# Four-layer graph network on one core: two bias/mask additions leave TensorE, an identity from VectorE, an earlier flag, and a new step order

## The edit

- `z1` loses its product with the unit matrix. GpSimd adds the mask to the rectified scores instead (`rmask1`, 512 elements per partition and graph), and `e1` on VectorE waits for that.
- `wo2` loses its two products with ones. VectorE adds the bias in a step of its own (`y2a`), and `y2b` does what `y2` did, from SBUF.
- The unit matrix, `lift` and an index are built by VectorE (with one small product) instead of GpSimd's `affine_select`.
- The weight preparation is cut into four steps that lie in the order between those of the graphs.
- The flag is computed after the last `eq1` by VectorE and one TensorE product; `partition_all_reduce` on GpSimd goes.
- The norms of layers two and three of the last three graphs go from GpSimd to VectorE.
- The order is laid out anew: the plan of every engine has other places, the adjacency buffers go from 3 to 5, those of `eq1` from 8 to 7, and the loads become three separate steps.

```diff
-    "sync": [("load", -56), ("aside", 7895), ("store", 10433)],
-    "tensor": [("proj0", 1186), ("s2_rows", 1340), ("pT0", 2529), ("agg0", 2749), ("xT1", 3690), ("tT", 3889),
-        ("z1", 4295), ("xw1", 4349), ("pT1", 4786), ("agg1", 5197), ("xT2", 5478), ("qk2", 5727), ("sc2", 5782),
-        ("v2", 5934), ("pT2b0", 6343), ("pT2b1", 6348), ("pT2a0", 6436), ("pT2a1", 6537), ("rs_rows", 6821),
-        ("agg2", 7245), ("wo2", 7425), ("xT3", 8669), ("hg3", 9273), ("agg3", 9729)],
...
-    "gpsimd": [("neg2", 2516), ("var0", 3047), ("rsq0", 3076), ("norm0", 3161), ("var1", 5308), ("rsq1", 5402),
-        ("norm1", 5418), ("rs_rep", 6513), ("var2", 7567), ("rsq2", 7597), ("norm2", 7605), ("var3", 9837),
-        ("rsq3", 10043), ("norm3", 10457)],
+    "sync": [("ld_xT", 6707), ("ld_adj", 7906), ("ld_w", 8043), ("ld_x", 8602), ("aside", 16291), ("store", 19013)],
+    "tensor": [("proj0", 8774), ("s2_rows", 9402), ("prep_a", 11038), ("pT0", 11053), ("prep_c", 11151),
+        ("agg0", 11161), ("prep_d", 11846), ("prep_b", 12046), ("xT1", 12143), ("tT", 12198), ("z1", 12448),
+        ("xw1", 12450), ("pT1", 12863), ("flag", 13095), ("agg1", 13150), ("xT2", 13535), ("qk2", 13667),
+        ("sc2", 13818), ("pT2b0", 14335), ("pT2a0", 14520), ("pT2a1", 14582), ("rs_rows", 15014), ("v2", 15091),
+        ("pT2b1", 15180), ("agg2", 15365), ("wo2", 15578), ("xT3", 16401), ("hg3", 16731), ("agg3", 17296)],
...
+    "gpsimd": [("var0", 11545), ("rsq0", 11592), ("norm0", 12023), ("neg2", 12065), ("rmask1", 12520),
+        ("var1", 13324), ("rsq1", 13342), ("norm1", 13471), ("rs_rep", 14753), ("var2", 16029), ("rsq2", 16104),
+        ("norm2", 16213), ("var3", 18121), ("rsq3", 18145), ("norm3", 18673)],
...
-    "adj": 3, "x": 3, "xT0": 2, "neg0": 3, "neg1": 3, "neg2": 6, "eq1": 8, "xw0": 3, "s2row": 2, "p0": 2, "p0T": 2,
+    "adj": 5, "x": 3, "xT0": 2, "neg0": 3, "neg1": 3, "neg2": 6, "eq1": 7, "xw0": 3, "s2row": 2, "p0": 2, "p0T": 2,
...
+AT_END = 3
+GRAPHS = {
+    **{step: (0, 1) for step in ("ld_w", "prep_a", "prep_b", "prep_c", "prep_d",
+                                 "c_prep_a", "c_prep_b", "c_prep_c", "c_prep_d")},
+    **{step: (-1, 0) for step in ("flag_a", "flag", "flag_b")},
+    **{step: (0, -AT_END) for step in ("norm2", "norm3")},
+    **{step: (-AT_END, 0) for step in ("end_norm2", "end_norm3")},
+}
...
-            def load(n):
+            def ld_adj(n):
                 if n >= RING["adj"]:
                     sp.wait_ge(sem("masks_ready"), n - RING["adj"] + 1)
                     sp.wait_ge(sem("eq1_ready"), n - RING["adj"] + 1)
+                    sp.wait_ge(sem("neg1_ready"), n - RING["adj"] + 1)
                 sp.dma_start(adj_in(n), adj_v[n]).then_inc(sem(f"adj_loaded{n % RING['adj']}"), 16)
...
+            def ld_w(n):
+                sp.wait_ge(sem("rows_zeroed"), 1)
+                for dst, src in weight_loads:
+                    sp.dma_start(dst, src).then_inc(sem("weights_loaded"), 16)
 
...
             def setup():
+                pe.wait_ge(sem("index_step"), 5)
+                pe.matmul(ps[:, 3, 0:P], index[0:1, :], ones_row[:, :], start=True, stop=True)\
+                    .then_inc(sem("setup_pe"), 1)
                 pe.wait_ge(sem("w0_loaded"), 16)
...
-            def setup_later():
+            def prep_a(n):
+                pe.wait_ge(sem("weights_ready"), 1)
                 pe.wait_ge(sem("consts_ready"), 2)
-                pe.wait_ge(sem("lift_ready"), 1)
                 pe.wait_ge(sem("weights_loaded"), WEIGHTS_LOADED)
-                pe.wait_ge(sem("weights_ready"), 1)
                 pe.matmul(ps[:, 0, 0:P], l1_w[:, W1L], lift[:, :], start=True, stop=True)
                 pe.matmul(ps[:, 0, P:2 * P], l3_w[:, WLT], lift[:, :], start=True, stop=True)\
-                    .then_inc(sem("setup_pe"), 1)
+                    .then_inc(sem("prep_ps"), 1)
+
...
+            def prep_c(n):
+                pe.wait_ge(sem("prep_sb"), 1)
+                pe.wait_ge(sem("rows_zeroed"), 2)
...
+            def prep_d(n):
+                pe.wait_ge(sem("prep_sb"), 2)
                 pe.matmul(ps[:, 0, 0:P], l1_part[:, 0, :], g_part[:, :], start=True, stop=False)
...
+            def flag(n):
+                o = bank("flag", n)
+                bank_free(pe, "flag", n)
+                pe.wait_ge(sem("excess_ready"), 2)
+                pe.matmul(o[0:1, 0:1], excess[:, :], xw0_all[:, 0, 0, D + 2:D + 3], start=True, stop=True)\
+                    .then_inc(sem("excess_ps"), 1)
...
             def z1(n):
                 o = bank("z1", n)
                 bank_free(pe, "z1", n)
-                pe.wait_ge(sem("masks_ready"), n + 1)
-                pe.matmul(o, ident_bf[:, :], neg1(n).rearrange("p t n -> p (t n)"), start=True, stop=False)
                 pe.wait_ge(sem("tT_sb"), n + 1)
                 for k in range(T):
                     last = pe.matmul(o[:, k * N:(k + 1) * N], tT(n)[:, k * P:(k + 1) * P], xT1(n),
-                                     start=False, stop=(k == T - 1))
+                                     start=True, stop=True)
                 last.then_inc(sem("z_ps"), 1)
...
             def wo2(n):
-                if n == 0:
-                    pe.wait_ge(sem("split_step"), 8)
                 o = bank("wo2", n)
                 bank_free(pe, "wo2", n)
                 pe.wait_ge(sem("onT_sb"), n + 1)
                 for k in range(T):
-                    pe.matmul(o[:, k * D:(k + 1) * D], onT(n)[:, k * P:(k + 1) * P], l2_w[:, WO],
-                              start=True, stop=False)
-                    last = pe.matmul(o[:, k * D:(k + 1) * D], ones_bf[:, :], bo_parts[:, :],
-                                     start=False, stop=True)
+                    last = pe.matmul(o[:, k * D:(k + 1) * D], onT(n)[:, k * P:(k + 1) * P], l2_w[:, WO],
+                                     start=True, stop=True)
                 last.then_inc(sem("wo_ps"), 1)
...
-                if n == 0:
-                    setup_later()
...
-                nc.vector.memset(ax_row[:, :], 0.0)
-                nc.vector.memset(minus_half[:, :], -0.5)
-                nc.vector.memset(ones_bf[:, :], 1.0).then_inc(sem("dve_setup"), 1)
+
...
+                    last = nc.vector.memset(index[:, k:k + 1], float(k))
+                last.then_inc(sem("index_step"), 1)
+                nc.vector.memset(ones_row[:, :], 1.0)
+                for k, size in enumerate((8, 16, 32, 64)):
+                    dve.wait_ge(sem("index_step"), k + 1)
+                    last = nc.vector.tensor_scalar(index[:, size:2 * size], index[:, 0:size], float(size), None, ALU.add)
+                    last.then_inc(sem("index_step"), 1)
...
-                nc.vector.memset(last_row[0:1, P - 1:P], 1.0)
+                dve.wait_ge(sem("setup_pe"), 1)
+                nc.vector.tensor_tensor(ident[:, :], index[:, :], ps[:, 3, 0:P], ALU.is_equal)\
+                    .then_inc(sem("consts_ready"), 1)
                 dve.wait_ge(sem("consts_ready"), 1)
-                nc.vector.tensor_copy(ident_bf[:, :], ident[:, :]).then_inc(sem("consts_ready"), 1)
-
-            def setup_biases():
-
-                dve.wait_ge(sem("weights_loaded"), WEIGHTS_LOADED)
-                rest = p2_all[:, RING["p2"] - 1, 0, 0:2, 0:D]
-                low = [low_parts[:, k, :] for k in range(3)]
-                done(nc.vector.tensor_copy(low[0], bo_row[:, :]), "split_step", 1)
-                done(nc.vector.tensor_tensor(rest[:, 0, :], bo_row[:, :], low[0], ALU.subtract), "split_step", 2)
...
             def masks(n):
                 dve.wait_ge(sem(f"adj_loaded{n % RING['adj']}"), 16 * (n // RING["adj"]) + 16)
                 free(dve, "neg0", n, "neg2_ready")
-                nc.vector.tensor_scalar(neg0(n), adj_in(n), 0.0, NEG_INF, ALU.is_equal, ALU.mult)
-                free(dve, "neg1", n, "z_ps")
+                nc.vector.tensor_scalar(neg0(n), adj_in(n), 0.0, NEG_INF, ALU.is_equal, ALU.mult)\
+                    .then_inc(sem("masks_ready"), 1)
+
+            def neg1_(n):
+                dve.wait_ge(sem(f"adj_loaded{n % RING['adj']}"), 16 * (n // RING["adj"]) + 16)
+                free(dve, "neg1", n, "rmask_ready")
                 nc.vector.tensor_scalar(neg1(n), adj_in(n), 0.0, NEG_L1 / SLOPE, ALU.is_le, ALU.mult)\
-                    .then_inc(sem("masks_ready"), 1)
+                    .then_inc(sem("neg1_ready"), 1)
...
             def e1(n):
-                dve.wait_ge(sem("relu_ready"), n + 1)
+                dve.wait_ge(sem("rmask_ready"), n + 1)
...
-            def y2(n):
+            def y2a(n):
                 dve.wait_ge(sem("wo_ps"), n + 1)
                 free(dve, "y", n, "x3_ready")
                 o = bank("wo2", n)[:, 0:T * D].rearrange("p (t d) -> p t d", t=T)
-                nc.vector.scalar_tensor_tensor(out=y_t[2](n), in0=o, scalar=0.0, in1=x2(n)[:, :, 0:D], op0=ALU.max, op1=ALU.add)\
-                    .then_inc(sem("y2_ready"), 1)
```

(123 more changed lines are left out.)

74 lines of the change are left out of this document (32 added, 42 removed), and 17 rows, old and new, of the table PLAN.

## What the kernel has to compute

```python
def gat0(h, adj, W, a):              # attention by a sum of two terms
    Wh = h @ W
    e = leaky_relu((Wh @ a1)[:, :, None] + (Wh @ a2)[:, None, :], 0.2)
    return softmax(where(adj == 0, -inf, e)) @ Wh

def gat1(feat, adj, ...):            # bilinear attention
    h = feat @ W
    logits = swap(h @ a_1) + h @ a_2 + (h @ a_12) @ swap(h)
    e = where(adj > 0, leaky_relu(logits, 0.2), -9e15)
    return elu(feat @ W_1 + (softmax(e) @ feat) @ W_2)

def mha2(x, adj, ...):               # 4 heads, mask adj or diagonal
    out = softmax(where(adj | eye, q @ k.T * scale, min)) @ v
    return relu(out @ Wo + bo)

def rel3(node, adj, ...):            # relation 1 by the loop weights; relations 2..40 only where adj holds such values
    return relu(sum over r of (adj == r) @ ((xW + b_r) * sigmoid(xW Wg + bg_r)))

for layer in (gat0, gat1, mha2, rel3):
    x = layernorm(x + layer(x, adj))
```

## The kernel as it stood

| | before |
|---|---|
| time, median of three | 519.46 us |
| time of the profiled execution | 518.74 us |
| span of the profile | 516.9 us |
| TensorE (PE) busy | 478.7 us, 93% of the span |
| ScalarE (ACT) busy | 425.1 us, 82% |
| VectorE (DVE) busy | 397.7 us, 77% |
| GpSimd (POOL) busy | 317.7 us, 61% |
| mean granted TensorE clock | 0.984 of full speed |
| 260 to 460 us: PE / ACT / DVE / POOL busy of 200 us | 200.0 / 180.8 / 165.3 / 137.6 us |
| 0 to 60 us: PE busy | 38.5 us |
| 480 to 517 us: PE busy | 20.7 us |
| `neg2` on GpSimd, 512 elements of bf16 per partition | 1161 ns a graph |
| `y2` on VectorE, 256 elements per partition | 415 ns a graph |

### Profiler output for the unedited kernel

The page is one execution under the profiler, slowest core; times in us unless marked ns, Lnnn a source line. Parts: engine busy times, 40 slices in busy tenths (PEclk is TensorE's granted clock), DMA queues, the critical chain, the costliest instruction groups (busy, mean ns, idle before and its releaser), DMA issues. The chain is left out here.

```text
span 516.9 us, 14050 instructions
## 1 busy us (share of the span) xinstructions
PE 478.7 (93%) x3964; PEld 411.4 (80%) x3964; DVE 397.7 (77%) x1558; ACT 425.1 (82%) x1261; POOL 317.7 (61%) x717
## 2 busy tenths in 40 slices
PE   3767899999999999999999999999999999999880
PEld 2556788888888898888888888888888888888660
DVE  3486788889888888889888888888987888766540
ACT  2444999989988888999898888898998988898740
POOL 3054456566766766666666676766676676664562
PEclk9988999999999999999999999999999999999996
DMA  6121101122122211222122221122212200000111
GB/s 188 30 83 41 42 13 53 53 63 61 55 63 62 62 44 37 58 63 63 52 64 62 63 58 31 49 63 62 63 52 64 62 23 22 22 22 22 32 32 30
DMA packets 40220, 26.92 MB, mean 52 GB/s; under 512 B 2641, under 2 KB 39889, under 8 KB 40146
## 3 DMA queue, kind: packets, MB, share of 16 engines
q1 hardware_dynamic: 40146, 26.03, 17.4%
HBM read 17.63 MB, written 8.39 MB: 50 GB/s over the span
## 5 line engine op out<-in xcount | busy, mean ns | idle before, releaser
L744 ACT ACTIVATE p<-p,nmax 128x256 f32<-128x256 f32 x256 | 126.6, 498 | 0.4 <-DVE nmax L941 0.4
L1140 POOL TENSOR_SCALAR x<-y,minus_mean,rstd 128x128 f32<-128x128 f32 x256 | 114.7, 458 | 17.7 <-issue 15.9
L1122 POOL TENSOR_TENSOR rstd<-ve,minus_half 128x2 f32<-128x2 f32 x128 | 101.9, 796 | 0.0
L941 DVE CUSTOM_DVE_ANT_0 p<-ps,neg 128x256 f32<-128x256 f32 x256 | 92.7, 419 | 6.6 <-PE ps L520 6.6
L1115 POOL TENSOR_SCALAR ve<-stats 128x2 f32<-128x2 f32 x128 | 24.7, 193 | 110.8 <-DVE stats L854 105.6
L753 ACT COPY p2T<-ps 128x512 f32<-128x512 f32 x128 | 75.0, 595 | 0.0
L531 PE MATMUL ps<-ident,p 128*128 128x128 f32 x512 | 71.7, 273 | 1.5 <-ACT p L744 1.5
L531 PEld LDWEIGHTS ps<-ident,p 128*128 128x128 f32 x512 | 57.4, 141 | 3.2 <-DVE nmax L941 1.4
L977 DVE SCALAR_TENSOR_TENSOR y<-ps,x 128x256 f32<-128x256 f32 x32 | 13.7, 427 | 56.6 <-PE ps L576 56.6
L854 DVE BATCH_NORM_STATS2 stats<-y 128x6 f32<-128x256 f32 x128 | 53.2, 415 | 2.3
L662 ACT COPY xT<-ps 128x256 f32<-128x256 f32 x96 | 36.6, 382 | 17.6 <-PE ps L400 17.1
(11 more groups left out here) (134 smaller groups left out, 1232.3 us busy)
## 6 DMA issues: line engine op xcount, KB each, us to landing
adj_in<-in_adj_dram SPq DMA_DIRECT2D x32, 256.0 KB, 3.0
xT<-in_xT_dram SPq DMA_DIRECT2D x32, 128.0 KB, 2.8
x_in<-in_x_dram SPq DMA_DIRECT2D x32, 128.0 KB, 3.0
x_aside<-x SPq DMA_DIRECT2D x32, 128.0 KB, 2.2
out_dram<-x SPq DMA_DIRECT2D x32, 128.0 KB, 1.8
l_w<-in_l_w_dram SPq DMA_DIRECT2D x1, 257.0 KB
l_w<-in_l_w_dram SPq DMA_DIRECT2D x1, 256.0 KB
first_w<-in_first_w_dram SPq DMA_DIRECT2D x1, 129.0 KB, 2.2
```

What stands on the lines that cost most here:

```text
L744: last = nc.scalar.activation(p2(n)[:, k, a, :], p2(n)[:, k, a, :], ACT.Exp, bias=nmax2(n)[:, k, a:a + 1], scale=-1.0, accum_out=sum2(n)[: ...
L941: last = nc.vector.tensor_tensor_reduce(p2(n)[:, k, a, :], bank("sc2", n, a)[:, k * N:(k + 1) * N], neg2(n)[:, k, :], -1.0, HIGHEST, ALU.a ...
L1122: nc.gpsimd.tensor_tensor(rstd[layer](n), ve[layer](n), minus_half[:, :], ALU.pow)\
L1140: last = nc.gpsimd.tensor_scalar(dst[:, k, 0:D], y_t[layer](n)[:, k, :], minus_mean[layer](n)[:, k:k + 1], rstd[layer](n)[:, k:k + 1], ALU ...
```

## Measured

Faster: a run takes 4.3% less time than it did.

The changed kernel takes 497.48 us (median of four, 495.95 to 498.53) beside 519.60 us of the kernel before in the same session: a ratio of 0.9573, with a 95% interval of 0.9543 to 0.9602. It is 22.1 us faster. The span of its profile is 495.0 us.

A forecast was written before the change was run, and what follows sets the result against it. The prediction took TensorE to set the pace in the steady state. From 519.5 us it took 11 us for the products, 7 for the start and 5 for the end: 496.5 us, predicted as 497 us, from 486 to 510 us.

The forecast's parts named there:

- TensorE sets the pace: Steady state: TensorE is always busy at 14.43 us a graph; ScalarE at 13.3 stays below the new 14.1 us.
- Products: 0.35 us a graph, 11 us in all: TensorE's stream: mask product 0.22 us, two bias products 0.11 us and a little for weights; 11 us saved over 32 graphs.
- the multiplication by 32: The 0.35 us saved on TensorE per graph was counted for all 32 graphs, giving 11 us.
- Start: 7 us, from the unit matrix on VectorE and from the preparation between the graphs: At the start: TensorE's 3.90 us matrix wait and weights holding everything up to 18.65 us; 7 us gained.
- End: 4 us for the flag and 1 us for the norms: At the end: 4 us from the flag's reduction, which started only at 514.50 us, and 1 us from last norms on VectorE.
- The strongest way to the other side: GpSimd's in-order queue: every graph waits for the mask addition, 37 us added against 23 saved, about 533 us; slower: 0.05.

## Afterwards

### Why the prediction was right

The forecast was 497 us, from 486 to 510, and the time was 497.5 us. The sign and the size held; of its three terms the products were put too high, and the start was put too low and in part down to the wrong thing.

**The main cause, outright.** Three parts of the change carry most of the 22.1 us, each found by undoing it alone in the changed kernel: the weight preparation spread between the graphs' steps (in one piece: 504.9 us, 7.4 us more), the three bf16 products taken off TensorE (put back: 504.8 us, 7.3 us more), and the early flag without `partition_all_reduce` (at the end again: 501.1 us, 3.7 us more). That is 18.4 us, a sum of single steps back and not a partition. The remaining 3.7 us are a net of gains and losses that were not taken apart: the first score row comes 3.3 us earlier (6.8 against 10.1 us), the end after the last residual is 1.3 us shorter even with the late reduction (10.3 against 11.6 us), the period is 0.05 us shorter with all products in both, and the drain is 4.4 us longer.

**TensorE sets the pace.** Said, and right. A period of one graph was 14.43 us, is 14.00 us, and is 14.38 us with the products back, at TensorE busy for 249 to 250 of 250 us in each case. ScalarE, at 13.3 us of work a graph, did not become the limit.

**Products: 0.35 us a graph, 11 us in all.** The price of a graph was near: 0.38 us, of which the mask product is 0.21 us and the two bias products 0.17 us rather than 0.11. The step that failed is the multiplication by 32: with the three products put back, the profiled kernel is only 6.6 us longer, 7.3 us by the medians. Between the ninth and the last graph's entry there are 23 periods, 8.7 us. In the fill the changed kernel is 2.3 us slower than with the products back, and in the drain no faster (80.1 and 80.2 us). Why is only partly known. 1.7 us of the 2.3 us arise between the second and the third graph, before the first mask addition on GpSimd, where the same eight products hold up TensorE for 1.33 us in the changed kernel and for 0.89 us in the other. The granted clock of TensorE between 20 and 40 us, and again between 460 and 480 us, is 0.91 of full speed in the changed kernel and 1.00 with the products back, which is worth at most 1.8 us each time. So the speed of TensorE in these stretches may account for much of the missing part; what the added steps on GpSimd and VectorE cost in the fill stays open.

**Start: 7 us, from the unit matrix on VectorE and from the preparation between the graphs.** The preparation alone is worth the whole of it, 7.4 us; yet not because the weights come earlier (the last one's copy starts at 18.75 us, against 18.65 us before), but because the second graph's score row no longer queues behind them (8.8 us in place of 17.2 us). Part of that price may be clock: with the preparation in one piece the granted clock was 0.83 from 20 to 50 us, against 0.94, and the same products kept TensorE busy 3.9 us longer. The unit matrix on VectorE adds nothing to the rest of the change: with it made by GpSimd's `affine_select` again the kernel took 497.1 us. The matrix had come at 9.3 us before since GpSimd did nothing from 1.6 to 9.05 us, and that pause is absent wherever `partition_all_reduce` is absent. Either remedy does alone: with the reduction back and the matrix on VectorE, GpSimd is held up until 10.3 us and the first score row still comes at 6.8 us. A kernel with both undone was not run, so the 3.3 us by which that row comes earlier than before can be given to neither.

**End: 4 us for the flag and 1 us for the norms.** Right: the stage after the last residual fell by 5.3 us, 4.0 us with the flag and 1.3 us with the rest; whether the norms made these 1.3 us was not tried. The Trainium skill says in "GPSIMD Engine Reference", section "Key points", that "for elementwise work, the DVE is structurally ~2× faster". The trace agrees in direction and falls short in size: a norm of 256 elements takes 0.60 us on VectorE and 0.88 us on GpSimd.

**What the forecast didn't see.** The new order shifts work between fill and drain. Compared with all products on TensorE in both, so that only start, order and end differ, the ninth graph enters 13.4 us earlier (84.2 against 97.7 us; the granted clock from 20 to 50 us was 1.00 against 0.89, which is worth at most 3.3 us of it), the steady periods take 1.1 us less (330.8 against 331.9 us), and the drain takes 4.5 us more (80.2 against 75.7 us). So, by the profiles, the forecast was 4.6 us too high on the products, 6.4 us too low on the start and fill (13.4 against 7), and had no term for the 4.5 us lost in the drain nor for the 1.1 us won in the periods. That the sum came out within half a microsecond in the time is partly luck.

**The strongest way to the other side was real.** The forecast named the mask addition in GpSimd's in-order queue, at up to 37 us added. With the products taken out but the old order kept the kernel took 578.1 us: GpSimd waited 1.35 us a graph for the rectified scores and added for 1.16 us, ahead of a root, and TensorE waited 1.75 us in each graph for the norm behind it; the period was 15.98 us. With five mask buffers in place of three the period stayed 15.98 us (573.9 us in all), so it was not the buffer. That it is the place in the queue is read from the trace: in the changed kernel GpSimd waits 0.7 us for the same input, and from 260 to 460 us TensorE waits for no norm of GpSimd. The bias step was in both of these runs, and its share was not measured alone. The Trainium skill, in "GPSIMD Engine Reference", section "Key points", also says that GpSimd can't access PSUM; this fits that the addition is on the rectified scores, which ScalarE has put into SBUF, and GpSimd's wait for that step is the one in the trace. No run here tried it from PSUM.

### What to carry to other kernels

Count on a saving on the pacing engine in the steady periods, and not as surely in fill and drain; here 0.38 us times 32 promised 12 us, the 23 steady periods gave 8.7 us and the whole gave 7. Before a difference of some 2 us between two kernels is explained by their steps, compare the granted clock, and the time of the same products, in that stretch. Taking work off the busiest engine pays only where the receiving in-order queue has its input ready at that place: the same edit gave -7 us in one order and +58 us in another. Before a late operation at the start is replaced, look at what its own engine did ahead of it: an idle stretch with no releaser can be removed or stepped around, and the gain is to be counted once.

### What the runs showed that was not expected

- With `partition_all_reduce` at the program's end, GpSimd stood still for 7.3 to 8.1 us at its start, after the first memsets; without it the same queue went on at once (1.18 us, and 3.97 us for a step that waits on VectorE). What it does in that time no row shows.
- The operation itself began 5.9 to 6.1 us after GpSimd's last step, for 0.38 us of work.
- Two bf16 products of 128 columns cost 0.17 us of the period, 0.085 us each, while one of 512 columns cost 0.21 us: four times the columns for 2.5 times the price.
- Between the second and the third graph the same eight f32 products held up TensorE for 1.33 us in the changed kernel and for 0.89 us in the one with the bf16 products back, at a granted clock that the profile gives as 1.00 from 10 to 20 us in both. The cause was not isolated.
- The mean GpSimd time of a norm instruction of 128 elements per partition rose from 458 to 601 ns in the changed kernel. With the mask product back on TensorE and no addition on GpSimd it was still 559 ns, so the greater part came with the new order; what in it does so was not isolated.
